# Attention of a two-expert-layer block: two batches' phases recast as sixteen equal units

**Profiler page.** The page is one execution under the profiler, slowest core; times in us unless marked ns, Lnnn a source line. Parts: engine busy times, 40 slices in busy tenths (PEclk is TensorE's granted clock), DMA queues, the critical chain, the costliest instruction groups (busy, mean ns, idle before and its releaser), DMA issues.

```text
span 1498.7 us, 22578 instructions
## 1 busy us (share of the span) xinstructions
PE 1276.3 (85%) x5748; PEld 801.0 (53%) x5749; DVE 783.0 (52%) x2038; ACT 495.3 (33%) x931; POOL 410.3 (27%) x328
## 2 busy tenths in 40 slices
PE   4452999999975789999899989898887499999997
PEld 4341666666652344545454555454443266666665
DVE  6553333333333566767767676767572333333333
ACT  3000222222210055554545454545554022222221
POOL 3666333433330000020202120201020333333333
PEclk9999999999996599999999999999999599999999
DMA  9724343434435352434343444333210334434343
GB/s 317 249 82 125 61 64 63 66 65 63 66 48 115 76 99 59 73 97 100 100 100 100 100 100 83 77 90 75 63 36 22 86 58 66 65 64 63 64 65 44
DMA packets 102884, 127.68 MB, mean 85 GB/s; under 512 B 16288, under 2 KB 75680, under 8 KB 102560
## 3 DMA queue, kind: packets, MB, share of 16 engines
q1 hardware_dynamic: 73808, 89.08, 24.3%
q0 software_dynamic: 27456, 36.46, 15.0%
q10 hardware_dynamic: 1552, 1.34, 0.4%
HBM read 64.83 MB, written 63.87 MB: 86 GB/s over the span
## 4 chain that ended last, share of the span: by engine, by line
PE 70%; DVE 11%; POOL 6%; issue 5%; DMA 4%; SPq 1%; ACT 1%; ACTq 0%; DVEq 0%; POOLq 0%
PE ps L584 17%; PE ps L602 16%; PE ps L861 7%; PE ps L798 7%; PE ps L809 5%; POOL xs_lists L454 5%; PE ps L593 4%; DVE mx L959 4%; PE ps L749 4%; DMA qst<-mT 2%; PE ps L575 2%; PE ps L1022 2%; PE ps L757 2%; PE ps L328 2%; DVE parts L312 1%
## 5 line engine op out<-in xcount | busy, mean ns | idle before, releaser
L959 DVE TENSOR_REDUCE mx<-ps 128x2 f32<-128x1024 f32 x256 | 307.9, 1220 | 99.8 <-PE ps L798 99.6
L909 ACT ACTIVATE probs<-ps 128x512 f32<-128x512 f32 x512 | 283.9, 597 | 220.1 <-PE ps L861 210.4
L584 PE MATMUL ps<-w1s,xT 128*128 x576 | 275.8, 602 | 0.6 <-ACT xT L615 0.4
L798 PE MATMUL ps<-kst,qst 128*128 128x512 f32 x512 | 228.9, 465 | 54.5 <-DMA qst<-mT 20.8
L602 PE MATMUL ps<-w2s,osb 128*128 x1152 | 272.2, 379 | 0.0
L861 PE MATMUL ps<-qst,kst 128*128 128x512 f32 x512 | 224.7, 443 | 9.0 <-ACT probs L909 7.2
L602 PEld LDWEIGHTS ps<-w2s,osb 128*128 128x128 f32 x1152 | 207.8, 190 | 22.4
L629 DVE COPY osb<-ps 128x512 f32<-128x512 f32 x144 | 99.6, 692 | 212.3 <-PE ps L593 212.3
L798 PEld LDWEIGHTS ps<-kst,qst 128*128 128x128 f32 x512 | 101.5, 203 | 153.8 <-DVE mx L959 83.4
L670 POOL DMA_INDIRECT out<-attn,tidx x72 | 112.0, 1556 | 192.0 <-DMA out<-attn,tidx 174.4
L670 POOL DMA_INDIRECT x_after_ffn<-attn,tidx x72 | 111.5, 1549 | 190.1 <-DMA x_after_ffn<-attn,tidx 174.6
(11 more groups left out here) (133 smaller groups left out, 1046.3 us busy)
## 6 DMA issues: line engine op xcount, KB each, us to landing
parts<-xs_lists SPq DMA_DIRECT2D x144, 130.0 KB, 2.1
qk_parts<-parts SPq DMA_DIRECT2D x64, 256.0 KB, 4.2
qst<-qk_parts SPq DMA_DIRECT2D x96, 128.0 KB, 4.3
kst<-qk_parts SPq DMA_DIRECT2D x96, 128.0 KB, 6.7
x<-in_L_attn_X SPq DMA_DIRECT2D x8, 512.0 KB, 4.1
w1s<-in_L_ffn_W SPq DMA_DIRECT2D x8, 512.0 KB, 6.6
w2s<-in_L_ffn_W SPq DMA_DIRECT2D x8, 512.0 KB, 7.8
x_after_ffn<-x SPq DMA_DIRECT2D x8, 512.0 KB, 6.6
```

The costliest lines, as they stand in the source:

```text
L584: mm = nc.tensor.matmul(ps[:, 2 + w, :], xsT[:, w, c * P:(c + 1) * P], w1s[:, ds(e, 1), c:c + 1, :].rearrange("p a b f -> p (a b f)"), sta ...
L798: return nc.tensor.matmul(ps[:, s % 4, :], qst[:, u3, pair, qt * P:(qt + 1) * P], kst[:, u3, 2 * pair + par, :], start=True, stop=True)
L909: nc.scalar.activation(probs[:, (32 * ubuf(b, c) + s) % PSLOTS, :], ps[:, 4 + s % 2, :], ACT.Exp, scale=LOGIT_SCALE).then_inc(s_exp, 1)
L959: nc.vector.tensor_reduce(dst, ps[:, bk:bk + 2, :].unsqueeze(2), AXX, ALU.max).then_inc(s_red, 1)
```

**Timings so far.**

| what | us |
|---|---|
| time, median of 3 (lowest, highest) | 1499.18 (1496.41, 1499.34) |
| the profiled execution's own time | 1500.72 |
| its span in the trace | 1498.7 |
| PE / DVE / ACT busy, whole span | 1276.3 / 783.0 / 495.3 |
| window 660 to 675, one of steady attention: PE / DVE / ACT busy | 13.62 / 8.86 / 7.42 of 15 |
| window 690 to 705: the same | 14.00 / 13.04 / 9.19 of 15 |
| window 675 to 690, preparation and projection: the same | 14.09 / 9.19 / 3.90 of 15 |
| from 480 to 1230 us, attention with its edges: the same | 649.15 / 479.08 / 343.80 of 750 |

**Task.**

```python
x = x + 0.5 * ffn(layernorm(x), Wg, W1, W2)      # x: 8 batches x 512 tokens x 256
x = x + attn(layernorm(x), W_qkv, b_qkv, W_out, b_out)
x = x + 0.5 * ffn(layernorm(x), Wg, W1, W2)

def ffn(x, Wg, W1, W2):            # 8 experts, hidden 512, the best 2 for each token
    topw, topi = top_k(softmax(x @ Wg), 2);  topw = topw / sum(topw)
    return sum_k topw[k] * (relu(x @ W1[topi[k]]) @ W2[topi[k]])

def attn(X, W_qkv, b_qkv, W_out, b_out):         # 16 heads of 16
    q, k, v = split(X @ W_qkv + b_qkv)           # per head
    return softmax(q @ k.T / 4) @ v @ W_out + b_out
```

**Change tried.** Attention becomes one sequence of 16 equal units of 32 steps. At step s, PE makes the maximum tile s + 8 of the next unit (before: s + 3), then score tile s. The scores rotate over three banks, the maxima over two, one tile to each bank and to each reduction. Everything else has fixed steps inside the units, in two remaining banks: an odd unit holds the norm, queries and keys of a later batch and the routing of an earlier one; an even unit holds a later batch's values, and the projection, residual sum and norm of an earlier batch. The maxima's transpose stands at step 25 of the unit before. The rows of the norms are computed by ACT and no longer by DVE, in room borrowed from the second weights of the last three experts, which are loaded again before expert layer 1. Queries and keys are stored in 12 smaller transfers per unit in the order of the stack, and a stack is loaded by 4 transfers in place of 14. The first two batches are both prepared before the first unit.

The old PE sequence that is taken out stands above with the kernel, and is left out of the diff.

```diff
     x1_tok = x1_dram.rearrange("(t p) d -> p t d", p=P)
-    qk_dram = nc.dram_tensor("qk_parts", [2, 4, P, S], F32, kind="Internal").ap()
-    qk_dram = nc.dram_tensor("qk_parts", [2, 4, P, S], F32, kind="Internal").ap()
+    qk_dram = nc.dram_tensor("qk_stacks", [2, 2, 2, 2, 3 * DH + 1, PAIRS, S], F32, kind="Internal").ap()
...
-        mx = sb("mx", [P, 32])
+        mx = sb("mx", [P, 2, 32])
...
+        scratch = w2s[:, E - 3:E].rearrange("p e c d -> p (e c d)")
+        xn_n = scratch[:, 0:TPB * D].rearrange("p (i d) -> p i d", d=D)
+        xn_r = scratch[:, TPB * D:TPB * (D + DX)].rearrange("p (i d) -> p i d", d=DX)
...
-        O_BANK, T_BANK, M_BANK = 6, 7, 3
+        O_BANK = 6
...
+                eng.wait_ge(s_w, 32 * E if q is x0 else 32 * E + 16 * 3)
...
+        NU = 2 * B
+        LEAD = 8
+        STORES = 16 * 12
+        LOADS = 16 * 4
...
+        def parts_of(b, c):
+            return part if b >= 2 or 2 * b + c == 0 else part_first[2 * b + c - 1]
+        def prepared(U):
+            b = (U + 3) // 2
+            return b if U % 2 and 2 <= b < B else None
+        def valued(U):
+            b = (U + 2) // 2
+            return b if U % 2 == 0 and 2 <= b < B else None
+        def projected(U):
+            return (U - 2) // 2 if U % 2 == 0 and U >= 2 else None
+        def routed(U):
+            return (U - 3) // 2 if U % 2 and U >= 3 else None
...
+            from_ = parts_of(b, c)
+            for n, (hi_rows, lo_rows) in enumerate((((0, 1), (2,)), ((0, 2), (1,)))):
+                for lo, rows in enumerate((hi_rows, lo_rows)):
+                    eng.wait_ge((s_hi, s_lo)[lo], 4 * b + 2 * c + n + 1)
+                    for row in rows:
+                        for par in range(2):
+                            eng.dma_start(stack_rows(b, c, n, row, par), from_[64 * par:64 * par + 64, 2 * n + lo, :].bitcast(F32)
+                                          ).then_inc(s_part, 16)
+            eng.wait_ge(s_part, STORES * (2 * b + c + 1))
+        def stack_rows(b, c, n, row, par):
+            return qk_dram[b % 2, c, n, par, DH * row:DH * row + DH].rearrange("d g n -> g d n")
+        def sp_stack(eng, b, c):
+            U = 2 * b + c
+            if U >= 3:
+                eng.wait_ge(s_sc, 32 * (U - 2))
+            eng.wait_ge(s_part, STORES * (U + 1))
             k_by_parity = kst[:].rearrange("p u (g r) s -> p u r g s", r=2)
-            rows = [(qst, 0, 0), (qst, 1, 0), (qst, 2, 1), (kst, 0, 2), (kst, 1, 3), (kst, 2, 2)]
-            for dst, row, src in rows:
-                for par in range(2):
-                    p0 = 64 * par + DH * row
-                    to = qst[p0:p0 + DH, u3] if dst is qst else k_by_parity[p0:p0 + DH, u3, par]
-                    eng.dma_start(to.bitcast(F32),
-                                  qk_dram[c, src].rearrange("(g r d) n -> r d g n", r=2, d=DH)[par]
-                                  ).then_inc(s_ld[c], 16)
+            for par in range(2):
+                p0 = 64 * par
+                eng.dma_start(qst[p0:p0 + 3 * DH + 1, ubuf(U)].bitcast(F32), qk_dram[b % 2, c, 0, par]
+                              ).then_inc(s_ld[ubuf(U)], 16)
+                eng.dma_start(k_by_parity[p0:p0 + 3 * DH, ubuf(U), par].bitcast(F32),
+                              qk_dram[b % 2, c, 1, par, 0:3 * DH]).then_inc(s_ld[ubuf(U)], 16)
+        def ring_free(eng, h):
+            U, r = divmod(h - 2, 33)
+            if h < 2:
+                return
+            if r == 2:
+                if U >= 1:
+                    eng.wait_ge(s_mev, U)
+            else:
+                eng.wait_ge(s_red, 32 * U + (r if r < 2 else r - 1) + 1)
+        def max_bank(U, s):
+            return (33 * U + (s if s < 2 else s + 1)) % 2
+        def negated_bank(U):
+            return (33 * (U + 1) + 2) % 2
+        def pe_max(eng, U, s):
+            b, c = divmod(U, 2)
+            if s == 0:
+                eng.wait_ge(s_ld[ubuf(U)], LOADS * (U // 3) + LOADS)
+            ring_free(eng, 33 * U + (s if s < 2 else s + 1))
+            pair, par, qt = s // 8, s % 2, (s % 8) // 2
+            nc.tensor.matmul(ps[:, max_bank(U, s), :], qst[:, ubuf(U), pair, qt * P:(qt + 1) * P],
+                             kst[:, ubuf(U), 2 * pair + par, :], start=True, stop=True).then_inc(s_mm, 1)
+        def pe_max_row(eng, U):
+            if U + 1 < NU:
+                ring_free(eng, 33 * (U + 1) + 2)
+            eng.wait_ge(s_red, 32 * U + 32)
+            nc.tensor.transpose(ps[0:32, negated_bank(U), 0:P], mx[:, U % 2, :], ident[:]).then_inc(s_mtr, 1)
...
+        def dve_max(eng, U, s):
+            if s == 0 and U >= 2:
+                eng.wait_ge(s_mtr, U - 1)
+            eng.wait_ge(s_mm, 32 * U + s + 1)
+            col = 16 * (s % 2) + s // 2
+            nc.vector.tensor_reduce(mx[:, U % 2, col:col + 1], ps[:, max_bank(U, s), :], AXX, ALU.max
+                                    ).then_inc(s_red, 1)
+        def score_bank(U, s):
+            return (2, 4, 5)[(32 * U + s) % 3]
+        def pe_score(eng, U, s):
+            b, c = divmod(U, 2)
+            if s == 0:
+                eng.wait_ge(s_mrow[c], 32 * b + 32)
+            if s >= 3 or U:
+                eng.wait_ge(s_exp, 32 * U + s - 2)
+            g, kt, hh = s // 16, (s % 16) // 4, s % 4
+            pair, par = 2 * g + hh // 2, hh % 2
+            nc.tensor.matmul(ps[:, score_bank(U, s), :], kst[:, ubuf(U), 2 * pair + par, kt * P:(kt + 1) * P],
+                             qst[:, ubuf(U), pair, :], start=True, stop=True).then_inc(s_sc, 1)
+        def act_exp(eng, U, s):
+            eng.wait_ge(s_sc, 32 * U + s + 1)
+            if s >= PSLOTS or U:
+                eng.wait_ge(s_pv, 8 * U + s // 4 - (PSLOTS // 4 - 1))
+            nc.scalar.activation(probs[:, (32 * U + s) % PSLOTS, :], ps[:, score_bank(U, s), :], ACT.Exp, scale=LOGIT_SCALE
+                                 ).then_inc(s_exp, 1)
...
-        LEAD = 3
-        PV_STEPS = (10, 18, 26)
...
-            def turn(b, before, after):
-                unit(before, 1, (b, 0, ubuf(b, 0)), None, after)
-                if after is not None:
-                    prep(after, before)
-                project(before, after)
-                unit(b, 0, (b, 1, ubuf(b, 1)), before, None)
-            prep(0, None)
...
+        A_BANK, T_BANK = 3, 7
+        def pe_unit(eng, U):
+            scored = 0 <= U
+            pr, vv, pj, rt = prepared(U), valued(U), projected(U), routed(U)
+            for s in range(32):
+                V, t = divmod(32 * (U + 1) + s + LEAD, 32)
+                if V < NU:
+                    pe_max(eng, V, t)
+                if s == 25 and U + 1 < NU:
+                    pe_max_row(eng, U + 1)
+                if scored:
+                    pe_score(eng, U, s)
+                    if s in (10, 18, 26):
+                        for m in (0, 1):
+                            pe_pv(eng, U, (s - 10) // 4 + m)
+                if U >= 1:
+                    if s == 2:
+                        for m in (6, 7):
+                            pe_pv(eng, U - 1, m)
+                    if s == 6:
+                        if vv is not None:
+                            eng.wait_ge(s_vs, 2 * vv + 1)
+                        elif U % 2 == 0:
+                            eng.wait_ge(s_at, 2 * U - 1)
+                        elif rt is not None:
+                            eng.wait_ge(r1.d, NSTEP * rt + 1)
+                        pe_heads(eng, 2 * U - 1, A_BANK)
+                if scored and s == (24 if U % 2 else 22):
+                    if U % 2 == 0:
+                        if pj is not None:
+                            eng.wait_ge(s_x2, 2 * pj + 1)
+                        pe_heads(eng, 2 * U, T_BANK)
+                    else:
+                        if pr is not None:
+                            eng.wait_ge(s_lo, 4 * pr + 3)
+                        else:
+                            eng.wait_ge(s_at, 2 * U)
+                        pe_heads(eng, 2 * U, A_BANK)
+                if vv is not None:
+                    if s == 0:
+                        eng.wait_ge(s_at, 2 * U - 1)
+                        pe_v(eng, 0, A_BANK)
+                    if s == 1:
+                        pe_v(eng, 1, A_BANK)
+                    if s == 3:
+                        eng.wait_ge(s_lo, 4 * vv + 4)
+                        pe_v(eng, 2, T_BANK)
+                    if s == 4:
+                        pe_v(eng, 3, T_BANK)
+                if pj is not None:
+                    if s == 8:
+                        if vv is not None:
+                            eng.wait_ge(s_vs, 2 * vv + 2)
+                        else:
+                            eng.wait_ge(r1.slot, NSLOT * ((U - 4) // 2) + 6)
+                        pe_attnT(eng, pj, 0, T_BANK)
+                    if s == 9:
+                        pe_attnT(eng, pj, 1, A_BANK)
+                    if s in (11, 12):
+                        pe_project(eng, pj, s - 11, T_BANK)
```

(254 more changed lines are left out.)

490 lines of the change are left out of this document (187 added, 303 removed).

**After the run.** New time over old: 1.0759, so slower.

The changed kernel takes 1612.57 us (median, 1610.76 to 1615.83) against 1499.26 us before: a ratio of 1.0759, with a 95% interval of 1.0733 to 1.0786. It is 113 us slower, where 33 us less were forecast.

A forecast was written before the change was run, and what follows sets the result against it. PE was taken to set attention's pace, with about 67 us of work per turn of two units; 562 us for 15 units plus about 13 us of preparation turn 609 into 575 to 577, giving 1466 us (1428 to 1494).

The forecast's parts named there:

- The pace of a unit: Attention's units: 37.5 us each in place of 40.6, so 562 us for 15 in place of 609.
- the single reductions: DVE's 64 reductions of 512 columns in attention: at 686 ns each, 44 us instead of 38.6.
- the way to the slower side that the prediction had named: Attention: with two single maxima banks PE and DVE wait for each other; 42 us per unit, about 1530 us; slower: 0.16.
- the 14 us in which PE waits in each turn of two units: Attention: PE waits for the row of maxima, evictions between dependent steps and reductions; some 14 us of about 81.
- Two smaller terms: Busy time per turn of two attention units: ACT near 42 us, DVE about 54 us, under PE's 67.
- A tile: PE in attention: in a row of equal tiles, a score or maximum tile starts 0.23 us after the one before.
- Loading the expert weights again: Before expert layer 1: the reloading of weights ends before that layer needs them.
- The tail: From the last row of maxima to expert layer 1: stays as it was.
- The second batch's preparation ahead of the first unit: Before attention's first unit: moved there from inside the 609 us, it still costs about 13 us.

**Why the prediction was wrong.**

**The main cause: stores that use 4 of 16 DMA engines.** The new stores of queries and keys have an address pattern whose outermost dimension is 4. While only they run, the DMA engines' share is 0.23 to 0.26 (4/16 is 0.25), at 83 to 99 GB/s. The second half of each batch's queries and keys reuses the buffer that the first half's stores read, so ACT waits 12 us for them in each of six batches (71.9 us in all), DVE waits for ACT and PE for DVE. And the first score tile comes 37.5 us later than before, since ACT waits for all stores of the first two batches (73.9 us; 34.0 us with contiguous stores) before it handles the first row of maxima. With another column order, which makes each of the same stores a contiguous block, the kernel took 1508.05 us in place of 1612.57: 104.5 of the 113 us. With the narrow pattern put alone into the kernel before it took 1625.5 us in place of 1498.15.

The prediction has no term for the stores at all. It priced engines and banks and put the new way through device memory at nothing, without a reason. The diff shows the pattern (`rearrange("d g n -> g d n")`); ACT's wait for the first half's stores, and the buffer that both halves use, were in the kernel before too. There the wide stores of 256 KB landed in 4.2 us and this wait came to 7.8 us in all, so the wait was cheap as long as the stores were. What the pattern would cost with a buffer for each half was not run.

Part of the cost of each stop is PE's clock. Over ten units of the middle the narrow stores cost 57 us. ACT's waits for them are 47.9 us of this; PE's busy time for the same work is 10.4 us longer, at a mean granted clock of 0.91 against 0.96. During a stop the clock fell from 1.00 to 0.50, and PE began again at 0.50.

**The pace of a unit: 37.5 us forecast.** The prediction expected the 15 units between the first and the last row of maxima to take 562 us in place of 609. They took 673.0 us, 606.3 us with contiguous stores, and 587.6 us with a third bank for maxima besides. The steady pace is best read over ten units of the middle, which are five full turns of a unit with and a unit without the preparation of a batch: 40.9 us per unit before, 48.1 us in the changed kernel, 42.4 us with contiguous stores and 41.3 us with the third bank too. So even without the stores the forecast gain of some 3 us per unit is not there. Two steps of the argument failed.

First, the prediction priced the single reductions rightly (686 ns forecast from a copy, 686 ns measured) and then let DVE disappear under PE because its sum was smaller. With two single banks PE cannot run ahead of DVE by more than two tiles, nor DVE live through 1.91 us of products with the values. Two single banks of maxima, put alone into the kernel before, made it 1533.92 us, 35 us more; single reductions over four banks made it 1494.62 us, 4 us less. In the changed kernel with contiguous stores a third bank for maxima, taken from the scores, gave 13.3 us back. This is the way to the slower side that the prediction had named, with 42 us per unit and about 1530 us; with contiguous stores 42.4 us and 1508 us were measured. It had been given too small a chance, but it is not why the kernel is 113 us slower: the prediction's slower case had no stores in it either.

Second, the 14 us in which PE waits in each turn of two units were taken as mostly removable by placing preparation and projection beside scores. With contiguous stores the wait for the row of maxima did go, except before the first unit. But the same dependences now stand inside the units, one or two steps behind their source, on engines that work in order. PE's matmuls wait up to 1.8 us for DVE's normalised heads, up to 0.6 us for ACT's norm rows and up to 1.0 us for the gate logits' input, and the weight loads at these places stand still up to 2.2, 1.7 and 1.3 us. In ten units of the middle PE's weight loads wait 178.0 us before the change and 182.4 us in the changed kernel with contiguous stores and three banks. The waits changed their names and roughly kept their sum, and so did the units (408.8 and 412.6 us). Three of these steps placed one step further from their source gave at most 6 us (1488.67 us). What keeps a unit at 41 us and not 37.5 stays open beyond this.

Two smaller terms were off as well. With contiguous stores ACT is busy 47.9 us in a turn where 42 were forecast, as the norm rows moved to it, and DVE 56.4 us where 54 were.

**What held.** A tile still costs PE 0.23 us where nothing holds it. Loading the expert weights again costs nothing: expert layer 1 lasts 309.0 us in both. The tail from the last row of maxima to expert layer 1 is 74.5 us against 72.9. The second batch's preparation ahead of the first unit, forecast at 13 us, costs little once the stores are wide: the first score comes 2.5 us earlier than before.

**What to carry to other kernels.**

When a transfer's layout changes, look at its outermost dimension and at who waits for the buffer that it reads; a share of busy DMA engines near 4/16 with every engine idle is the sign of a pattern that is too narrow. A ring of banks between two in-order engines has to be priced by its depth as well as by the sums of their busy times: here two banks for maxima in place of four cost 35 us, while PE's work stayed the same and DVE's stayed well below it. Laying a phase beside another does not by itself hide its waits: where a dependent step stands one or two steps behind its source, they came back under other lines. When two kernels of different rhythm are compared, take whole turns.

**What had not been expected of the hardware.**

Stores of 256 KB in four blocks of 64 KB ran as slowly as the changed kernel's 2 KB rows: 0.27 of the DMA engines' time and 104 GB/s, where a window with nothing but contiguous 128 KB stores had a share of 0.81 and 180 GB/s. Narrow stores are slow to issue as well: twelve of them whose data had been ready took 14.70 us to issue (from 484.92 us in the changed kernel) and 8.70 us as contiguous ones (from 474.40 us). And 512 reductions of 512 columns (682 ns each, over four banks) were a little better for the whole kernel than 256 of 1024 columns (1220 ns), although DVE is 13 us longer at them.
